# Gather depth in layer 0, order of VectorE's work in layer 2, and two-tensor forms in the dense passes of a four-layer graph network

## The diff under test

In layer 0 the gathers issued before the scatters go from 16 groups to 19, the buffers for gathered rows from 4 groups to 8 and the buffers for sums from 17 to 20. In layer 2 the eight masks of a group move from the end of VectorE's work on a group to its beginning, ahead of `same` and of the copy of the messages of the group before. In the dense passes of layers 1 and 2 the `tensor_scalar` that makes the degree at least 1 becomes a `tensor_tensor` with a tile of ones. In the dense pass of layer 3 `has` (a `tensor_scalar`) and `keep` (a second one on it) become one `scalar_tensor_tensor` with a tile of 0.5, and `deg` becomes one with a tile of 2.0.

```diff
...
             link(nc.vector.memset(m.eps[:, :], EPS))
+            link(nc.vector.memset(m.halves[:, :], 0.5))
+            link(nc.vector.memset(m.twos[:, :], 2.0))
             dve.wait_ge(*made.at(8))
...
 
-    ahead = 16
+    ahead = 19
     with ExitStack() as ctx:
         st = Stage(nc, m, ctx, "e0")
-        mg = Merge(st, m, m.key_src, m.lidx_src, m.off_src, m.table[0], D, True, 17)
-        gx = [st.ring(f"gx{s}", 4, [P, T, D]) for s in range(2)]
-        gx_in = [st.slots(f"gx{s}_in", 4) for s in range(2)]
+        mg = Merge(st, m, m.key_src, m.lidx_src, m.off_src, m.table[0], D, True, 20)
+        gx = [st.ring(f"gx{s}", 8, [P, T, D]) for s in range(2)]
+        gx_in = [st.slots(f"gx{s}_in", 8) for s in range(2)]
         ea, ea_in = st.ring("ea", 3, [P, B]), st.slots("ea_in", 3)
...
             def gather(g, s, j, n):
-                if j == 0 and g >= 4:
-                    pool.wait_ge(*turned.at(2 * (g - 4) + s + 1))
-                pool.indirect_dma_start(out=gx[s][g % 4][0:n, j, :], out_offset=None, in_=a["x"][:, :],
+                if j == 0 and g >= 8:
+                    pool.wait_ge(*turned.at(2 * (g - 8) + s + 1))
+                pool.indirect_dma_start(out=gx[s][g % 8][0:n, j, :], out_offset=None, in_=a["x"][:, :],
                                         in_offset=ids_at((m.ids_src, m.ids_dst)[s], g, j, n)).then_inc(*gx_in[s].up(g))
...
             n = len(tiles_of(g))
-            sig = gx_in[s].sems[g % 4]
-            eng.wait_ge(*sig.at(16 * (T * (g // 4) + n)))
+            sig = gx_in[s].sems[g % 8]
+            eng.wait_ge(*sig.at(16 * (T * (g // 8) + n)))
 
...
                     for j, n in enumerate(tiles_of(g)):
-                        last = nc.tensor.transpose(turn[s][:, j * P:j * P + n], gx[s][g % 4][0:n, j, :], m.ident[0:n, 0:n])
+                        last = nc.tensor.transpose(turn[s][:, j * P:j * P + n], gx[s][g % 8][0:n, j, :], m.ident[0:n, 0:n])
                     last.then_inc(*turned.up())
...
             for g in range(G + 1):
+                if layer == 2 and g < G:
+                    n = edges_of(g)
+                    dve.wait_ge(*kind_in.at(g))
+                    dve.wait_ge(*turn_read.at(g + 1))
+                    if g >= 2:
+                        dve.wait_ge(*msg_mm.at(g - 1))
+                    for r in range(R):
+                        last = nc.vector.scalar_tensor_tensor(masked[g % 2][:, r, 0:n], kind[g % 2][:, 0:n], float(r),
+                                                              xf[g % 2][:, 0:n], ALU.is_equal, ALU.mult)
+                    last.then_inc(*masked_done.up())
                 if g < G:
...
                 if layer == 2 and g < G:
-                    n = edges_of(g)
                     mg.dve_lead(dve, g)
-                    dve.wait_ge(*kind_in.at(g))
-                    dve.wait_ge(*turn_read.at(g + 1))
-                    if g >= 2:
-                        dve.wait_ge(*msg_mm.at(g - 1))
-                    for r in range(R):
-                        last = nc.vector.scalar_tensor_tensor(masked[g % 2][:, r, 0:n], kind[g % 2][:, 0:n], float(r),
-                                                              xf[g % 2][:, 0:n], ALU.is_equal, ALU.mult)
-                    last.then_inc(*masked_done.up())
 
...
                     dve.wait_ge(*tb_in.at(t))
-                    nc.vector.tensor_scalar(deg[t % 2][0:n, :], tb[t % 5][0:n, :, D], 1.0, None, ALU.max
+                    nc.vector.tensor_tensor(deg[t % 2][0:n, :], tb[t % 5][0:n, :, D], m.ones[0:n, 0:K], ALU.max
                                             ).then_inc(*deg_done.up())
...
                     dve.wait_ge(*tb_in.at(t))
-                    nc.vector.tensor_scalar(deg[t % 2][0:n, :], tb[t % 5][0:n, :, D], 1.0, None, ALU.max
+                    nc.vector.tensor_tensor(deg[t % 2][0:n, :], tb[t % 5][0:n, :, D], m.ones[0:n, 0:K], ALU.max
                                             ).then_inc(*deg_done.up())
...
         deg, inv = st.ring("deg", 2, [P, K]), st.ring("inv", 2, [P, K])
-        has, keep = st.ring("has", 2, [P, K]), st.ring("keep", 2, [P, K])
+        keep = st.ring("keep", 2, [P, K])
         deg_done, inv_done, part_done = (st.count(x) for x in ("deg_done", "inv_done", "part_done"))
...
                         dve.wait_ge(*part_done.at(t - 1))
-                    nc.vector.tensor_scalar(has[t % 2][0:n, :], tb[t % 5][0:n, :, D], 0.0, -0.5, ALU.is_gt, ALU.mult)
-                    nc.vector.tensor_scalar(deg[t % 2][0:n, :], tb[t % 5][0:n, :, D], 1e-9, 2.0, ALU.add, ALU.mult
-                                            ).then_inc(*deg_done.up())
+                    nc.vector.scalar_tensor_tensor(keep[t % 2][0:n, :], tb[t % 5][0:n, :, D], 0.0, m.halves[0:n, :],
+                                                   ALU.is_le, ALU.max)
+                    nc.vector.scalar_tensor_tensor(deg[t % 2][0:n, :], tb[t % 5][0:n, :, D], 1e-9, m.twos[0:n, :],
+                                                   ALU.add, ALU.mult).then_inc(*deg_done.up())
                 if 0 <= t - 7 < U:
...
                     dve.wait_ge(*deg_done.at(t + 1))
-                    nc.vector.tensor_scalar(keep[t % 2][0:n, :], has[t % 2][0:n, :], 1.0, None, ALU.add)
                     nc.vector.reciprocal(inv[t % 2][0:n, :], deg[t % 2][0:n, :]).then_inc(*inv_done.up())
...
                                                                              "eps"))
-        m.sink = sb("sink", [P, T])
+        m.sink, m.halves, m.twos = sb("sink", [P, T]), sb("halves", [P, K]), sb("twos", [P, K])
         m.ids_src, m.ids_dst = sb("ids_src", [P, TILES], I32), sb("ids_dst", [P, TILES], I32)
...
```

## The computation

```python
# layer 0
msg = softplus([x[src], x[dst], edge_attr] @ W1 + b1) @ W2 + b2
agg = segment_sum(msg, src, N)
upd = softplus([x, agg] @ U1 + ub1) @ U2 + ub2
out = (upd - mean0(upd)) * rsqrt(var0(upd) + EPS) * gamma + beta
# layer 1
mean = segment_sum(x[dst], src, N) / maximum(deg, 1.0)
out = [x, mean] @ W.T + b
# layer 2, 8 relations
agg = segment_sum((x @ W_rel[edge_type])[src], dst, N)
out = relu(x @ W_self.T + b + agg / maximum(deg, 1.0))
# layer 3
m = sigmoid(relu(x[src] @ W1a + x[dst] @ W1b + b1) @ W2 + b2)
w = m / (segment_sum(m, src, N)[src] + 1e-09)
agg = segment_sum(w * x[dst], src, N)
out = relu(where(deg > 0, 0.5 * x + 0.5 * agg, x) @ Wl + bl)
```

## Where the time went without the edit

| what | value |
|---|---|
| time, median of 3 runs | 2985.06 us (2980.31 to 2986.37) |
| the profiled execution: time, span | 2980.55 us, 2978.5 us |
| PE busy | 1988.1 us (67% of the span) |
| GpSimd (POOL) busy | 1704.8 us (57%) |
| VectorE (DVE) busy | 1480.4 us (50%) |
| ScalarE (ACT) busy | 846.5 us (28%) |

### Profiler output for the unedited kernel

One profiled execution on the slowest core, in us unless ns is written; L12 is line 12 of the kernel. 1 busy time (PEld: TensorE's weight loads), 2 busy tenths in 40 slices (PEclk: granted clock), 3 DMA queues, 4 the chain that ended last, 5 costly groups with the idle time before them and its releaser, 6 DMA issues. The chain is left out here.

```text
span 2978.5 us, 37920 instructions
## 1 busy us (share of the span) xinstructions
PE 1988.1 (67%) x14181; PEld 1781.3 (60%) x14181; DVE 1480.4 (50%) x2454; ACT 846.5 (28%) x1388; POOL 1704.8 (57%) x1188
## 2 busy tenths in 40 slices
PE   3994332597995445467737787699944445539997
PEld 2883221465995444467637777699933334439997
DVE  3552110396553112159955655488831111149997
ACT  0111110383332001046510100365521111115554
POOL 4753688300002787756637776444447777767773
PEclk9997666798997666789969999899976666769999
DMA  4999633596996665389846664698633333357772
GB/s 149 360 343 365 168 62 43 143 406 264 393 396 256 156 161 139 47 304 387 318 159 178 158 178 74 229 278 276 222 96 59 63 59 58 50 169 250 261 262 117
DMA packets 224308, 599.92 MB, mean 201 GB/s; under 512 B 33412, under 2 KB 88020, under 8 KB 215680
## 3 DMA queue, kind: packets, MB, share of 16 engines
q1 hardware_dynamic: 113728, 404.83, 38.7%
q0 software_dynamic: 75136, 64.66, 14.9%
q10 hardware_dynamic: 35264, 128.02, 10.8%
HBM read 337.29 MB, written 260.09 MB: 201 GB/s over the span
## 5 line engine op out<-in xcount | busy, mean ns | idle before, releaser
L319 POOL DMA_INDIRECT table<-e_sums,all_lidx_src x294 | 467.5, 1590 | 170.4 <-issue 84.1
L290 PE MATMUL pair<-e_msg,e_same 128*128 128x132 f32 (+2 forms) x1944 | 307.1, 326 | 44.6 <-issue 40.2
L290 PEld LDWEIGHTS pair<-e_msg,e_same 128*128 128x128 f32 (+1 forms) x1944 | 296.6, 239 | 60.9 <-issue 58.6
L798 POOL DMA_INDIRECT e_gx<-x,all_ids_dst x98 | 98.0, 1000 | 408.3 <-POOLq L547 378.8
L257 DVE SCALAR_TENSOR_TENSOR e_same<-e_krow,all_key_src,all_mask 128x128 f32<-128x128 f32 (+4 forms) x294 | 142.3, 543 | 168.6 <-PE pair L290 90.8
L1237 POOL TENSOR_TENSOR d_part<-d_tb,d_inv 128x1024 f32<-128x1024 f32 (+1 forms) x49 | 133.9, 2732 | 154.0 <-DVE d_inv L1316 154.0
L302 ACT COPY e_sums<-pair 128x264 f32<-128x264 f32 (+1 forms) x196 | 64.6, 380 | 523.4 <-PE pair L290 495.0
L1076 PEld LDWEIGHTS pair<-all_w_self,d_xf 128*128 128x128 f32 (+1 forms) x1568 | 208.2, 193 | 7.4
L828 PE MATMUL pair<-all_ident,e_gx 128*128 128x128 f32 x196 | 43.0, 357 | 248.7 <-DMA e_gx<-x,all_ids_dst 167.0
L1076 PE MATMUL pair<-all_w_self,d_xf 128*128 128x128 f32 (+1 forms) x1568 | 208.8, 277 | 0.0
L1032 DVE TENSOR_REDUCE d_ss<-d_sq 128x8 f32<-128x1024 f32 (+1 forms) x147 | 178.1, 1212 | 52.6 <-ACT d_sq L1025 52.6
(11 more groups left out here) (192 smaller groups left out, 4799.8 us busy)
## 6 DMA issues: line engine op xcount, KB each, us to landing
table<-all_zero SPq DMA_DIRECT2D x66, 1188.0 KB
d_tb<-table SPq DMA_DIRECT2D x144, 528.0 KB, 6.2
x<-d_xo ACTq DMA_DIRECT2D x144, 512.0 KB, 6.7
d_xs<-x SPq DMA_DIRECT2D x144, 512.0 KB, 5.0
e_xt<-in_xt SPq DMA_DIRECT2D x49, 512.0 KB, 7.8
d_xt<-in_xt SPq DMA_DIRECT2D x49, 512.0 KB, 6.1
table<-e_z SPq DMA_DIRECT2D x48, 512.0 KB, 5.3
d_tb<-table SPq DMA_DIRECT2D x48, 512.0 KB, 6.1
```

The source lines that it names most:

```text
L290: last = nc.tensor.matmul(m.bank[j // 2][0:n, (j % 2) * w:(j % 2) * w + w], self.same[g % 2][0:sizes[i], i, j * P:j * P + n], self.msg[g % ...
L319: pool.indirect_dma_start(out=self.table[:, :], out_offset=index(self.lidx[0:n, c:c + 1]), in_=self.sums[g % self.depth][0:n, j, :], in_of ...
L798: pool.indirect_dma_start(out=gx[g % 4][0:n, j, :], out_offset=None, in_=m.x[layer][:, :], in_offset=ids_at(ids, g, j, n)).then_inc(*gx_in ...
```

## On the chip

The edit hardly moved the run time (+0.22%).

| | time |
|---|---|
| before, median of 20 runs | 2987.28 us (2980.31 to 2997.92) |
| after, median of 20 runs | 2993.91 us (2986.26 to 2999.86) |
| ratio | 1.0022, 95% interval 1.0013 to 1.0030 |
| span of the profiled execution after | 2994.6 us |

What follows compares the result with a forecast made beforehand. Passes run in sequence, bounded by GpSimd's issue in layer 0's edges and a VectorE-GpSimd ring in layer 3's dense pass. Gains of 16 (layer 0), 0 (layer 2), 16 (layer 3) and 4 us (layer 1) took 2985 to 2949 us; range 2922 to 2972.

Steps and rivals of the forecast that it cites:

- the 36 us forecast: Whole kernel: summed gain of 16 us, 0, 16 us and 4 us off 2985 us; chance of faster 0.93.
- the 20 us forecast for the dense passes of layers 3 and 1: Dense passes: gains from two-tensor forms, 16 us in layer 3 and 4 us in layer 1.
- net 0, within 6 us: Layer 2's edge pass: masks moved earlier, message copy up to half a microsecond later per group, no net change.
- the masks' wait: Layer 2's edge pass: masks take 4.94 us, ending just as TensorE wants them; made earlier they are no wait.
- the later message copy: Layer 2's edge pass: masks and `same` ahead of the message copy make it up to half a microsecond later per group.
- Layer 3's dense pass: 16 us were forecast: Layer 3's dense pass: the ring opens and TensorE is next, 6% of some 275 us.
- the condition that the two-tensor forms are not held up: Layer 3's dense pass: the 16 us gain comes only if GpSimd does not delay the two-tensor forms.
- the unit's ring: Layer 3's dense pass: `has` ends with GpSimd's `d_part`; degree, sum, reciprocal follow before GpSimd restarts, setting 6.12 us per unit.
- Layer 1's dense pass: 4 us were forecast: Layer 1's dense pass: same hold-up as layer 3, smaller, but DMA engines are full, so 4 us gained.
- Layer 0's edge pass: 16 us were forecast: Layer 0's edge pass: three groups gathered earlier spare 24 us of GpSimd's tail, less 8 us of delayed stores.
- its two terms: Layer 0's edge pass: some 19 of 24 gathers at 1.25 us spared, 24 us; stores delayed by 8 us.
- The slower outcome that the prediction named: Whole kernel: about 2998 us if stores slip too far, later copies stretch layer 2, two-tensor forms are held; slower had chance 0.03.

## Afterwards

### Why the prediction was wrong

**Main cause.** The change made the kernel slower, 2993.91 us against 2987.28 us, because with the masks first in layer 2 the zeros for layer 3's table (1188 KB a chunk) go out while a group's gathers are under way. The gathers then land a median of 5.2 us after their issue and not 2.7 us, and layer 2's edge pass takes 401.3 us and not 370.3 us (single traces; another of the same layer 2 took 393.8 us). With the masks first but the zeros held until a group has been turned, the pass takes 375.6 us and the kernel 2969.13 us, as with the masks put back (375.5 us, 2970.09 us). In the kernel before, with the masks last, but the zeros held back to about the time of the gathers, the pass takes 404.6 us and the kernel 3021.08 us against 2986.19 us; there, gathers land late in about every second group only. The loss of the changed kernel, 24 us by the medians and 26 to 31 us by the traces, is larger than the 17 us that layer 0 gives. Without it the change gains 16 us (2970.09 against 2986.19 us), under half of the 36 us forecast, because the 20 us forecast for the dense passes of layers 3 and 1 did not come either.

**Layer 2: net 0, within 6 us, was forecast; the step that failed.** The prediction said that the masks were no wait any more, that the message copy came up to half a microsecond later, and that the two cancelled. It weighed the masks' wait against the later message copy, and as far as it went that was right: with the zeros out of the way the new order costs and brings nothing that can be told. It left out whom the end of the masks lets go. SyncE issues its transfers in program order; it waits for the masks to free the buffer of the row of edge types, and the zeros stand behind that wait. In the kernel before, this wait happened to end as the next group was turned, so the zeros ran beside the scatters, which had a whole group's time to land. The Trainium skill (DMA: Bandwidth & Descriptors, section "Queues, rings and completion order") says that each DMA engine takes packets in turn from the queue rows that have work; the traces agree in so far as gathers from GpSimd's queue land later while zeros from SyncE's queue are under way, 5.2 against 2.7 us. A second effect goes along: the granted clock of TensorE in a 250 us window of the pass was 0.90 after, 0.97 before, 0.95 with the zeros moved, and between 1583 and 1777 us of the trace after the product of every second group took 9.1 to 9.6 us and that of the others 7.3 us; before, most took 7.4 us and every fifth 8.5 to 8.8 us. In the trace after, a turn that TensorE had awaited idle for 3.88 us was followed by a product of 9.44 us, the next, after 1.77 us, by one of 7.31 us. Over the pass, 11 of the 31 us are longer matmuls (277.7 us busy against 266.4 us) and 20 us are idle time of TensorE; with the zeros moved it was busy for 270.1 us and idle for 105.5 us, so most of both goes.

**Layer 3's dense pass: 16 us were forecast, 1.5 us came; the second step that failed.** The forecast had the condition that the two-tensor forms are not held up, and the sum counted it as met. They are held up: `keep` takes 1.45 us as the one-tensor form did (median 1447 ns against 1452 ns), and ends with GpSimd's second product of the unit. That this hold-up closes the unit's ring was right: with the sum of squares moved ahead of `keep`, the unit falls from 6.04 to 5.75 us, the pass from 314.8 to 305.4 us. The Trainium skill (SBUF — State Buffer, section "Who interferes with whom") states that VectorE's instructions of `tensor_scalar` kind can run in modes that take the port pair shared with GpSimd, for which whoever issues first has it for the whole instruction, and that an instruction with two SBUF inputs contends with a GpSimd instruction that reads SBUF. The traces agree in so far as both forms are held, 1.45 us each.

**Layer 1's dense pass: 4 us were forecast, none came** (227.4 us before, 228.6 us after). The two-tensor form is held here too: the degree operation has a median of 726 ns as `tensor_scalar` and 722 ns as `tensor_tensor`, and 155 to 159 ns at the least. What this pass would gain without the hold was not tried.

**Layer 0's edge pass: 16 us were forecast, 17.1 us came.** The mechanism was right; its two terms were off in opposite directions, so that the sum came out so close is luck. The stores were delayed by 1.1 us and not 8 us (first scatter at 254.25 against 253.16 us). By that, the gathers taken out spared 18.2 us (17.1 + 1.1) and not 24 us, some 15 of 24 gathers at 1.25 us each: without gathers between them the scatters of the early groups only wait longer for those before them (11.25 against 8.58 us), so that by this estimate some 9 gathers, not 5, had been hidden there. The gain itself is firm: layer 0's dense pass began its first matmul at 552.8 to 555.2 us in the four traces with the change in layer 0, and at 571.5 and 572.0 us in the two without.

**The slower outcome that the prediction named, about 2998 us, lay near the measured time, and that is luck too.** It had three causes: stores delayed by more than the earlier gathers spare, a later message copy that stretches every group of layer 2, and two-tensor forms that are held up. Only the last came true; the stores were delayed by 1.1 us, the later message copy cost nothing that can be told, and the zeros, which it did not name, made the loss.

### What to carry to other kernels

When an operation is moved, look not only at who waits for its result but at every queue that is released by its end: what stands behind that wait in an in-order queue moves too, and a large transfer that nobody waits for can come to lie on one that somebody does. Give such a transfer a release of its own, at a moment when the transfers that it disturbs have time to land. And before changing the form of an operation that a neighbouring engine holds up, find out whether the new form is held up as well; moving it to a time when the neighbour is done was worth 12.7 us here (2981.24 against 2993.91 us), the new form next to nothing.

### What was not expected of the hardware

- A 128x8 `scalar_tensor_tensor` with two operands in SBUF waits for a running GpSimd `tensor_tensor` just as a `tensor_scalar` does (1447 and 1452 ns median, 154 to 157 ns when GpSimd is idle). A `tensor_reduce` of 128x1024 from SBUF (1.22 us) and a `scalar_tensor_tensor` with one operand in PSUM (1.21 us) ran beside GpSimd without a longer time.
- The hold goes the other way too, it seems: in layer 3's dense pass GpSimd's product of `x` and `keep`, which starts 0.15 us after an addition of two SBUF operands on VectorE (1.17 us), takes 2.77 us, and its other product, of the same size, 1.89 us. The first product of `x` and `keep` in the pass, before which no such addition has started, takes 1.89 us as well. This was only read, not tried.
- A 1188 KB write from one queue made gathers of 64 KB from another land at a median of 5.2 us and not 2.7 us, although the DMA engines' mean share in a window of that pass was only 0.60 (0.67 before).
